# A four-layer transformer block on one core: x of the third layer kept in SBUF, and a final stage that stores each output row once

## What was changed

x of stage 3 gets eight buffers, one for each pair, in memory that lives to the end of the kernel (the unused tile `gap` is made smaller by as much), so that it is neither stored to `out` nor waits for a buffer. In stage 4 GpSimd adds beta to these buffers, a pair at a time. In stage 5 ScalarE takes the square root of the variance plus epsilon and VectorE its reciprocal, in place of GpSimd's power; for six of the pairs GpSimd adds x after VectorE's product with gamma; for pairs 3 and 6 VectorE does all of (z + shift) * gamma, and then times the scale plus x, in two scalar_tensor_tensor per chunk, and ScalarE's normalising step is left out. Every piece is stored to `out` once by a plain transfer. Left out below are renamings of `x2[j % 4]`, memsets and dropped waits on the old stores.

```diff
--- before.py
+++ after.py
@@ -146,6 +146,7 @@
         idxJ = G.sb("idxJ", [128, 4, E0], U32)
         wJ = G.sb("wJ", [128, 4, E0])
         mhalf = G.sb("mhalf", [128, 1])
+        epsb = G.sb("epsb", [128, 1])
 
         const_g = sig("const_pool")
 
...
@@ -1406,8 +1408,9 @@
         te = M6.sb("te", [128, 2, VISITS], I32)
         gam = M6.sb("gam", [128, D])
         bet = M6.sb("bet", [128, D])
+        x2 = M6.ring("x2", B // 2, [128, 4, D])
         M4 = Mem()
-        M4.sb("gap", [128, E1, 8, D])
+        M4.sb("gap", [128, 8, 4, D])
         firsts = M4.ring("firsts", 2, [128, 8, 5])
         before = M4.ring("before", 2, [128, 8, 5])
         carry = M4.sb("carry", [128, 8, 5])
@@ -1429,7 +1432,6 @@
         i8 = M4.sb("i8", [128, 4, 8], U32)
         po = M4.sb("po", [128, B // 2, 4, 2], U32)
         cn = M4.sb("cn", [128, 6, 8])
-        x2 = M4.ring("x2", 4, [128, 4, D])
         z3 = M4.ring("z3", 3, [128, 4, D])
         Q3 = M4.ring("Q3", 2, [128, 4, D])
         zT = M4.ring("zT", 2, [128, 2, 512])
@@ -1442,8 +1444,7 @@
         r3_ld, init_st, pad_st = sig("top2_w_loaded"), sig("slots_cleared"), sig("pads_cleared")
         sl_g, v_sl = sig("pool_empty_slots"), sig("dve_empty_slots")
         ct_ld = ring("ctxT_loaded", 2)
-        x2_ld = ring("x2_loaded", 4)
-        x3_st = ring("x3_stored", 4)
+        x2_ld = ring("x2_loaded", B // 2)
         z_st = ring("z_stored", 3)
         sx_st = sig("slots_written")
         pe_l1, v_l1, a_l1, g_l1 = sig("pe_linear"), sig("dve_linear"), sig("act_linear"), sig("pool_linear")
@@ -1604,11 +1605,11 @@
             def x_stats(j):
                 if j >= 2:
                     v.wait_ge(*a_l1.of("x+", 2 * j - 3))
-                v.wait_ge(*x2_ld[j % 4].of(j))
-                moments(sm3[j % 2][:, 1, :, :], x2[j % 4], "x", j)
+                v.wait_ge(*x2_ld[j].of(j))
+                moments(sm3[j % 2][:, 1, :, :], x2[j], "x", j)
 
             def add_attention(b):
-                x = x2[b // 2 % 4][:, chunks(b), :]
+                x = x2[b // 2][:, chunks(b), :]
                 v.wait_ge(*pe_l1.of("Q", b))
                 v.wait_ge(*a_l1.of("x+", b))
                 v.tensor_tensor(x, x, qb3.of(b)[:, :].rearrange("p (c d) -> p c d", c=2), ALU.add).then_inc(*v_l1.up("x3", b))
...
@@ -1904,10 +1905,7 @@
                 sp.dma_start(c3T[j % 2][:, :, :], A["ctxT"][:, pair_rows(j)].rearrange("(k p) t -> p k t", p=128)).then_inc(*ct_ld[j % 2].up(j, by=16))
 
             def x_in(j):
-                if j >= 4:
-                    sp.wait_ge(*x3_st[j % 4].of(j - 4))
-                    sp.wait_ge(*a_l1.of("z", 2 * j - 7))
-                sp.dma_start(x2[j % 4][:, :, :], by_chunk(dACC[pair_rows(j), :])).then_inc(*x2_ld[j % 4].up(j, by=16))
+                sp.dma_start(x2[j][:, :, :], by_chunk(dACC[pair_rows(j), :])).then_inc(*x2_ld[j].up(j, by=16))
 
             sp.wait_ge(*pe_ex.of("x", E0 - 1, 3))
             sp.wait_ge(*pe_ex.of("up", E0 - 2, 3, 1))
@@ -1924,8 +1922,6 @@
             ctxT_in(4)
             for i in STEPS:
                 if at(i) is not None:
-                    sp.wait_ge(*v_l1.of("x3", 2 * i + 1))
-                    sp.dma_start(by_chunk(out[pair_rows(i), :]), x2[i % 4][:, :, :]).then_inc(*x3_st[i % 4].up(i, by=16))
                     if i and at(i + 4) is not None:
                         ctxT_in(i + 4)
                     sp.wait_ge(*a_l1.of("z", 2 * i + 1))
...
@@ -2188,9 +2184,10 @@
                     gather(i + 3)
                 if i == 4:
                     g.wait_ge(*ln_ld.all())
-                if 0 <= i - 4 < B:
-                    g.dma_start(by_chunk(out[rows(i - 4), :]), bet[:, :].unsqueeze(1).to_broadcast([128, 2, D]), accum_op=ALU.add
-                                ).then_inc(*beta_st.up(i - 4, by=16))
+                    g.wait_ge(*a_l1.of("z", B - 1))
+                if 0 <= i - 4 < PAIRS:
+                    g.tensor_tensor(x2[i - 4][:, :, :], x2[i - 4][:, :, :], bet[:, :].unsqueeze(1).to_broadcast([128, 4, D]),
+                                    ALU.add).then_inc(*beta_st.up(i - 4))
                 for tt in reversed(blocks(i)):
                     g.wait_ge(*(v_t if tt == blocks(i)[-1] else a_t).of("yw", i))
                     if i and tt == blocks(i)[-1]:
@@ -2245,12 +2242,14 @@
         fsm = M8.ring("fsm", PAIRS, [128, 4, 16])
         zc = M8.ring("zc", PAIRS, [128, 4, D])
         nc_ = M8.ring("nc", 4, [128, 4, D])
-        xc = M8.ring("xc", 3, [128, 4, D])
-        ADDED = 2 * (PAIRS - 3)
         BY_ACT = (3, 6)
-        fz_ld, fx_ld = ring("moe_loaded", B), ring("x3_loaded", 3)
-        out_ad, out_st = ring("out_added", 8), sig("out_stored")
+        fz_ld = ring("moe_loaded", B)
+        out_st = ring("out_stored", 8)
         v_f, a_f, g_f = sig("dve_final"), sig("act_final"), sig("pool_final")
+
+        def free_nc(eng, b):
+            if b >= 8:
+                eng.wait_ge(*out_st[b % 8].of(b - 8))
 
 
         def dve_stage5(v):
@@ -2261,10 +2260,6 @@
 
             def stats(j):
                 s = fsm[j]
-                if j in BY_ACT:
-                    v.wait_ge(*a_f.of("squares", j))
-                    v.tensor_scalar(s[:, :, 9:10], s[:, :, 13:14], 1.0 / D, EPS, ALU.mult, ALU.add).then_inc(*v_f.up("v", j))
-                    return
                 for c in range(4):
                     if c % 2 == 0:
                         v.wait_ge(*fz_ld[2 * j + c // 2].of())
@@ -2274,35 +2269,50 @@
                 for c in range(4):
                     ins = v.bn_aggr(s[:, c, 6:8], s[:, c, 0:6])
                 ins.then_inc(*v_f.up("a", j))
-                v.wait_ge(*v_f.of("a", j))
-                v.tensor_scalar(s[:, :, 9:10], s[:, :, 7:8], EPS, None, ALU.add).then_inc(*v_f.up("v", j))
 
             def shift(j):
                 s = fsm[j]
-                v.wait_ge(*g_f.of("r", j))
-                mean, sign = (s[:, :, 11:12], 1.0) if j in BY_ACT else (s[:, :, 6:7], -1.0)
-                v.scalar_tensor_tensor(out=s[:, :, 10:11], in0=mean, scalar=sign, in1=s[:, :, 8:9],
-                                       op0=ALU.mult, op1=ALU.mult).then_inc(*v_f.up("b", j))
-
-            def scale(b):
+                v.wait_ge(*a_f.of("d", j))
+                v.reciprocal(s[:, :, 8:9], s[:, :, 9:10]).then_inc(*v_f.up("r", j))
+                if j not in BY_ACT:
+                    v.wait_ge(*v_f.of("r", j))
+                    v.scalar_tensor_tensor(out=s[:, :, 10:11], in0=s[:, :, 6:7], scalar=-1.0, in1=s[:, :, 8:9],
+                                           op0=ALU.mult, op1=ALU.mult).then_inc(*v_f.up("b", j))
+
+            def weigh(b):
                 n = nc_[b // 2 % 4][:, chunks(b), :]
                 v.wait_ge(*a_f.of("n", b))
                 v.tensor_tensor(n, n, gam[:, :].unsqueeze(1).to_broadcast([128, 2, D]), ALU.mult).then_inc(*v_f.up("g", b))
-                if b >= ADDED:
-                    v.wait_ge(*v_f.of("g", b))
-                    v.wait_ge(*fx_ld[(b - ADDED) // 2].all())
-                    v.tensor_tensor(n, n, xc[(b - ADDED) // 2][:, chunks(b), :], ALU.add).then_inc(*v_f.up("y", b))
+
+            def whole(j):
+                s, n = fsm[j], nc_[j % 4]
+                free_nc(v, 2 * j)
+                free_nc(v, 2 * j + 1)
+                for c in range(4):
+                    ins = v.scalar_tensor_tensor(out=n[:, c, :], in0=zc[j][:, c, :], scalar=s[:, c, 11:12], in1=gam[:, :],
+                                                 op0=ALU.add, op1=ALU.mult)
+                ins.then_inc(*v_f.up("centred", j))
+                v.wait_ge(*v_f.of("centred", j))
+                v.wait_ge(*v_f.of("r", j))
+                v.wait_ge(*beta_st.all())
+                for c in range(4):
+                    ins = v.scalar_tensor_tensor(out=n[:, c, :], in0=n[:, c, :], scalar=s[:, c, 8:9], in1=x2[j][:, c, :],
+                                                 op0=ALU.mult, op1=ALU.add)
+                    if c % 2:
+                        ins.then_inc(*v_f.up("y", 2 * j + c // 2))
 
             for j in range(PAIRS + 1):
-                if j < PAIRS:
+                if j < PAIRS and j not in BY_ACT:
                     stats(j)
                 if j == 1:
                     v.wait_ge(*ln_ld.all())
-                if j:
-                    scale(2 * j - 2)
-                    scale(2 * j - 1)
+                if j and j - 1 not in BY_ACT:
+                    weigh(2 * j - 2)
+                    weigh(2 * j - 1)
                 if j < PAIRS:
                     shift(j)
+                if j in BY_ACT:
+                    whole(j)
                 if j + 2 in BY_ACT:
                     negative_mean(j + 2)
 
@@ -2321,48 +2331,52 @@
                     ins = a.activation(banks[c].t[:, 0:256], zc[j][:, c, :], ACT.Square, bias=fsm[j][:, c, 11:12], accum_out=fsm[j][:, c, 13:14])
                 ins.then_inc(*a_f.up("squares", j))
 
+            def deviation(j):
+                s = fsm[j]
```

(67 more changed lines are left out.)

## The program it belongs to

```python
x = x + _L0_xattn_ref(_layernorm(x, axis=-1), ctx_1024, ctx_1024, ...)   # mLSTM attention
x = x + _L0_ffn_ref(_layernorm(x, axis=-1), ...)                         # 16 experts, top tokens of each, and a shared one
x = x + _L1_xattn_ref(_layernorm(x, axis=-1), ctx_1024)                  # masked linear attention
x = x + _L1_ffn_ref(_layernorm(x, axis=-1), ...)                         # 8 experts, top 2 of each token

def _L1_xattn_ref(Q, K):
    scores = jnp.einsum('btd,bsd->bts', K, K)
    mask = jnp.tril(jnp.ones((Lq, Lq), dtype=scores.dtype))
    return Q + jnp.einsum('bts,bsd->btd', scores * mask[None, :, :], Q)

def _L1_ffn_ref(x, Wg, bg, W1, b1, W2, b2, gamma, beta):
    ...
    y = jnp.einsum('bteh,ehd->bted', h, W2) + b2[None, None]
    out = jnp.einsum('bted,bte->btd', y, combine)
    return _layer_norm(x + out, gamma, beta)      # (r - mu) * rsqrt(var + 1e-5) * gamma + beta
```

## Baseline

| | us |
|---|---|
| median of 3 runs | 1306.05 |
| lowest and highest | 1305.92, 1315.34 |
| the profiled execution's own time | 1308.79 |
| its span in the profile | 1307.0 |

### One profiled run, no edit

One profiled execution on the slowest core, in us unless ns is written; L12 is line 12 of the kernel. 1 busy time (PEld: TensorE's weight loads), 2 busy tenths in 40 slices (PEclk: granted clock), 3 DMA queues, 4 the chain that ended last, 5 costly groups with the idle time before them and its releaser, 6 DMA issues.

```text
span 1307.0 us, 24046 instructions
## 1 busy us (share of the span) xinstructions
PE 1137.5 (87%) x8296; PEld 1047.4 (80%) x8296; DVE 920.0 (70%) x1964; ACT 805.7 (62%) x1611; POOL 650.7 (50%) x581
## 2 busy tenths in 40 slices
PE   3789999988879999999968961999999999999950
PEld 2678787877768888888867751999999999999950
DVE  5677787687666666666547635787888888888857
ACT  3756566643336655656536531778878878788846
POOL 2435433443255655566344774256565645445326
PEclk8658999999999999999988765999999999999985
DMA  6544332221345686676557542557776875555539
GB/s 213 189 147 150 135 137 101 95 83 48 121 145 165 162 236 171 188 193 190 113 122 243 172 131 71 170 130 169 178 171 142 180 187 143 140 150 151 142 86 240
DMA packets 145593, 199.35 MB, mean 153 GB/s; under 512 B 29025, under 2 KB 121313, under 8 KB 138433
## 3 DMA queue, kind: packets, MB, share of 16 engines
q1 hardware_dynamic: 109472, 154.53, 36.2%
q0 software_dynamic: 35040, 42.75, 19.2%
q10 hardware_dynamic: 960, 0.54, 0.1%
HBM read 147.24 MB, written 50.53 MB: 151 GB/s over the span
## 4 chain that ended last, share of the span: by engine, by line
PE 69%; DVE 12%; issue 5%; ACT 5%; POOL 4%; DMA 2%; another core or an unknown queue 1%; SPq 0%; DVEq 0%; ACTq 0%; POOLq 0%
PE quad L2011 17%; PE pb L2030 15%; PE quad L1200 12%; PE pb L1215 6%; PE quad L298 4%; PE pb L352 4%; PE pb L366 2%; DVE Dm L527 2%; PE pb L264 1%; PE quad L1992 1%; ACT Dm L839 1%; PE quad L1480 1%; POOL dACC L1346 1%; PE pb L1185 1%
## 5 line engine op out<-in xcount | busy, mean ns | idle before, releaser
L2198 POOL DMA_INDIRECT dOUT<-y,es x71 | 118.1, 1663 | 197.9 <-DVE y L2109 179.3
L2030 PE MATMUL pb<-wh,hh 128*128 128x256 f32 x568 | 164.2, 289 | 0.3 <-DVE hl L2096 0.2
L2030 PE MATMUL pb<-wh,hl 128*128 128x256 f32 x568 | 160.6, 283 | 0.0
L2030 PE MATMUL pb<-wl,hh 128*128 128x256 f32 x568 | 160.6, 283 | 0.0
L1346 POOL DMA_INDIRECT dACC<-ye,idxJ x64 | 100.3, 1567 | 103.6 <-ACT ye L1310 54.7
L2160 ACT ACTIVATE gl<-quad,b1c 128x256 f32<-128x256 f32 (+1 forms) x312 | 124.5, 450 | 14.4 <-PE quad L2011 11.0
L2011 PE MATMUL quad<-xh,wh 128*128 128x256 f32 (+1 forms) x624 | 125.6, 283 | 1.5 <-DVE xl L2083 1.5
L2011 PE MATMUL quad<-xh,wl 128*128 128x256 f32 (+1 forms) x624 | 125.5, 283 | 0.0
L2011 PE MATMUL quad<-xl,wh 128*128 128x256 f32 (+1 forms) x624 | 125.4, 283 | 0.0
L2078 DVE TENSOR_TENSOR wl<-W,wh 128x1024 fp32r<-128x1024 f32 x78 | 95.2, 1222 | 40.9 <-ACT wh L2131 27.4
L2096 DVE TENSOR_TENSOR hl<-gl,hh 128x512 fp32r<-128x512 f32 (+1 forms) x156 | 98.9, 641 | 29.5 <-ACT hh L2165 27.0
(11 more groups left out here) (290 smaller groups left out, 3297.5 us busy)
## 6 DMA issues: line engine op xcount, KB each, us to landing
w2r<-in_W SPq DMA_DIRECT2D x39, 1024.0 KB
MB<-dM SPq DMA_DIRECT2D x16, 1024.0 KB, 5.2
wraw<-in_Wg SPq DMA_DIRECT2D x16, 512.0 KB
wraw<-in_Wu SPq DMA_DIRECT2D x16, 512.0 KB
wraw<-in_Wd SPq DMA_DIRECT2D x16, 512.0 KB
W<-in_W SPq DMA_DIRECT2D x8, 1024.0 KB
b2c<-in_b SPq DMA_DIRECT2D x39, 128.0 KB
xp<-in_x SPq DMA_DIRECT2D x16, 256.0 KB, 5.1
```

Of the source, the lines that this page charges most:

```text
L2030: ins = pe.matmul(bank.t[:, 0:256], a_[s][:, c, 128 * tt:128 * tt + 128], b_[n % 3][:, 256 * c:256 * c + 256], start=half == 0 and m == 0, ...
L2198: g.indirect_dma_start(out=dOUT[:, :], out_offset=bass.IndirectOffsetOnAxis(ap=es[i % 6][:, tt, 1:2].bitcast(U32), axis=0), in_=y1[i % 2][ ...
```

## A guess before measuring

The prediction took TensorE to bound the stage of expert tiles, and saw most gain in the final stage, which no TensorE work covers: 0.5 + 1.5 + 3 - 1 = 4 us off 1306.05, 1302 us, between 1294 and 1309.

## Timing with the edit

The kernel now needs 1.8% more time.

| | before | after |
|---|---|---|
| median, us | 1310.69 (10 runs) | 1335.22 (10 runs) |
| lowest and highest | 1305.92, 1315.60 | 1330.65, 1338.45 |
| the profiled execution's own time | 1308.79 | 1339.54 |
| its span in the profile | 1307.0 | 1337.8 |

The ratio is 1.0185, with a 95% interval from 1.0162 to 1.0207: the kernel became slower by 24.5 us. The two profiled executions lie 30.8 us apart, and the trace divides that. The program splits each fp32 operand of a matmul into a high and a low part: xh and xl for a tile's rows, wh and wl for the weights, hh and hl for the hidden values. ScalarE mostly makes the high parts and VectorE the low ones. The first and the last matmul that reads xh bound the stage of expert tiles; the first load of zc, the rows for the final norm, begins the final stage.

What follows compares the result with a forecast made beforehand.

Steps and rivals of the forecast that it cites:

- Off the path: Stage of expert tiles: eight GpSimd additions, about 2.7 us each, 22 us in all, don't set the pace of busy TensorE.
- its price for a GpSimd addition: A 128x512 tensor_tensor on GpSimd takes 1366 ns; by that a 128x1024 addition takes about 2.7 us.
- the sum said 3.5 us less: Final stage: 1.5 us for VectorE's work and 3 us for its waits come off, 1 us comes back.
- 1 us was given back: Final stage: last addition moves from VectorE (0.69 us) to GpSimd (1.37), and GpSimd's adds lengthen some VectorE operations: 1 us back.
- 3 us were taken off for VectorE's waits: Final stage: short root and reciprocal replace eight GpSimd powers, and accumulating transfers stop competing with loads: 3 of 5 us idle.
- the stretch that the forecast counted: Final stage: from VectorE's first step on the sums of pair 3 to its last addition, 27.8 us, about 23 busy.
- 1.5 us were taken off for VectorE's work: Final stage: additions and gamma products leave VectorE, sixteen scalar_tensor_tensor come in; its work falls by only 1.5 us.
- 4.2 + 2.7 - 5.6: Final stage, VectorE: six final additions (4.2 us) and four gamma products (2.7) go; sixteen scalar_tensor_tensor (5.6) come.
- The sixteen accumulating transfers: Stage of expert tiles: these beta transfers go, but they didn't set its pace, with DMA at 0.62 and TensorE busy.
- Linear attention: There the store of x goes and x no longer waits for a free buffer: half a microsecond gained.
- the strongest way to the other side: Final stage: ScalarE table reloads or GpSimd's twelve additions slowing VectorE make some 1312 us; slower by over 1% got 0.04.
- Its other half: Final stage: sqrt shares no table with ScalarE's other functions, so it is reloaded around each of the eight roots.

## Afterwards

### Why the prediction was wrong

The forecast was 1302 us, between 1294 and 1309, and it gave 0.04 to slower by over 1%. The kernel took 1335.22 us beside 1310.69 us for the kernel before, a ratio of 1.0185 (1.0162 to 1.0207). Of the 33 us between forecast and time, 4.6 are the starting point: the forecast counted from 1306.05, the median of three executions, and that of ten is 1310.69. The rest is the change: 4 us less were expected, and 24.5 us more came.

**The main cause: GpSimd's additions stop VectorE.** While GpSimd adds two tensors in SBUF, a VectorE instruction with two inputs in SBUF makes no headway: in the eight cases of the stage of expert tiles it ended about its own length behind the addition. In the stage of expert tiles GpSimd now adds beta to x in eight additions of 128x1024, 2.5 us each. Beside each of them one VectorE row is drawn out. VectorE makes the low parts of the operands that are split in a high and a low part for the matmuls: hl of the hidden values, wl of the weights. Two hl, 1.3 us without the addition, take up to 3.5, and one wl, 1.2 us without it, takes 3.7. With these eight additions left out the stage of tiles fell from 459.2 to 441.5 us (440.9 before) and the ratio to 1.0081; the kernel before with eight such additions on an unused tile, and no other part of the change, took 1.0184 times its time (22.9 us of it in the stage of tiles; that it matches the 1.0185 of the whole change is chance). With all additions of GpSimd replaced by memsets that kept it busy as long, in the same places, the ratio was 1.0032 and the stage took 441.5 us. The Trainium skill, SBUF — State Buffer, section "Who interferes with whom", has the rule: a DVE instruction with two SBUF inputs contends with a GpSimd instruction that reads SBUF, and not with one that only writes it. The runs agree on both halves: 3.71 us instead of 1.22 beside an addition, 1.23 beside a memset.

**"Off the path" was the step that failed.** The forecast took 22 us of GpSimd work in the stage of tiles as free, since TensorE was busy 254.93 of 255 us there. GpSimd's own time was free indeed, as the memsets show (it was busy 127.64 us of the 255). But TensorE waits for the low parts that VectorE makes, and VectorE was busy 83% of that stretch (210.67 of 255 us). In the kernel before TensorE never stood between 860 and 990 us; in the kernel after it stood mostly for a wl (engine, line, what it waited for, us in total, times, longest):

```profile
PE pb L2026 <- DVE wl L2074: 7.7, 5, 2.9
```

The eight stops, some 2.1 us each, summed to about 17 us on VectorE, and the stage became 18.3 us longer.

**The trace of the kernel before already showed it.** The forecast took its price for a GpSimd addition from 32 additions of 128x512 in the first stage. Beside one of them a VectorE product of 128x512 with two SBUF inputs took 1.43 us; its median is 0.69:

```profile
281.40 1.43 DVE L555 TENSOR_TENSOR hh<-Oo,nn 128x512 f32<-128x512 f32 x1
281.00 1.27 POOL L1015 TENSOR_TENSOR hls<-gf,hhs 128x512 fp32r<-128x512 f32 x1
```

A tensor_scalar of 128x256, with one tensor as input, took 1.29 to 1.38 us beside six others, instead of 0.41. So VectorE instructions with two inputs aren't the only ones that are held. A VectorE instruction of 128x512 with one of its two inputs in PSUM overlapped such additions 18 times and never took over 0.69 us.

**TensorE paid for the stop twice.** One of the eight, in windows of the kernel after:

```profile
888.00:892.00 4.00, 3.66 (x31) 3.49 (x30) 3.12 (x4) 3.94 (x9) 3.39 (x3) 1.00 0.46 49
892.00:896.00 4.00, 1.10 (x10) 0.86 (x8) 3.97 (x3) 3.85 (x8) 2.72 (x2) 0.87 0.30 55
896.00:900.00 4.00, 4.00 (x19) 4.00 (x20) 3.91 (x5) 0.00 (x0) 0.00 (x0) 0.50 0.68 178
900.00:904.00 4.00, 4.00 (x29) 4.00 (x29) 1.39 (x4) 1.99 (x4) 1.16 (x1) 0.77 0.29 119
904.00:908.00 4.00, 4.00 (x36) 4.00 (x35) 3.22 (x5) 2.78 (x6) 3.35 (x3) 1.00 0.54 65
```

(Columns: window, its length, busy us and instructions of PE, PEld, DVE, ACT and POOL, the granted clock, DMA share, GB/s.) TensorE stood 2.9 us for the wl that the addition at 892.39 us held up. Then the granted clock was 0.50, that is 1.2 GHz, and only 19 matmuls fit into 4 us instead of 36; about 6 us after the restart it was 1.00 again. Over the 150 us with additions, 10.0 us went in standing and about 7.4 us in the lower clock. Not every stop did this: the two that hit a wl cost TensorE 2.9 us of standing each, the other six 4.2 us together. Behind the one at 909.83 us TensorE had no gap, and the clock stayed at 1.00.

**In the final stage the sum said 3.5 us less, and it took 10.7 us more** (from the first load to the end, 51.4 instead of 40.7). Three terms were wrong. (VectorE's part is the time from its first statistics to its last instruction.)

- 1 us was given back for VectorE operations that GpSimd's additions lengthen and for the slower last addition. With the twelve additions of x left out the stage took 42.5 us, so they cost 8.9 us. Of that, VectorE's part explains 5.7 us (42.8 instead of 37.1): three products with gamma of 1.6 us instead of 0.69, three steps on four elements a partition of 1.02 us instead of 0.17, and two groups of four scalar_tensor_tensor of 2.64 us instead of 1.64. Another 1.3 us is the last addition on GpSimd before the last store. The last 2.0 us lie behind the issue of that store: the program ends 4.6 us after it, but 2.6 us after it without the additions and in the kernel before. With memsets at the end it is 4.6 us too, so this part has to do with GpSimd's late work and not with SBUF. The trace shows what it is: GpSimd's last step in the program is an instruction named DRAIN. In the kernel after (its duration in ns, then its start in us):

```profile
L90 POOLq DRAIN  x1: 5712/5712/5712, 1331.8 to 1331.8; - x1
```

  It ends 4.4 us behind GpSimd's last instruction (1333.13 us) and 2.0 us behind the DRAIN of SyncE, which stands behind the waits for the stores. In the kernel before GpSimd's last instruction ended at 1299.27 us, and its DRAIN was over 3 us ahead of SyncE's.
- 3 us were taken off for VectorE's waits. Without any addition they rose, from 7.9 to 10.3 us (35.5 us with 27.6 busy before; 37.1 with 26.8 busy). In the stretch that the forecast counted, from pair 3 on, they rose from 5.6 to 8.7 us. Root and reciprocal do shorten each pair's chain: the wait for GpSimd's power, 3.5 us, became 1.1 us of waiting for the root. But at pairs 3 and 6, which VectorE now does alone, it stands 2.18 us in front of the products of the pair ahead (0.65 and 0.68 before), because ScalarE takes the squares and the root first. ScalarE in turn had nothing to do for 7.75 us at each of these pairs in the kernel after.
- 1.5 us were taken off for VectorE's work; the forecast's own terms, 4.2 + 2.7 - 5.6, make 1.3. Without the additions it fell from 27.6 to 26.8 us, right in direction and 0.8 us in size. The sixteen scalar_tensor_tensor of 128x256, put at 0.35 us each, took 0.41: 6.6 us in sum and not 5.6.

**What held.** The sixteen accumulating transfers that are gone brought nothing in the stage of tiles: 440.9 us before, 440.9 without any GpSimd addition. Linear attention gained nothing that can be seen beside its spread: the stage of tiles began between 813.1 and 821.9 us in the traces of the kernels with the change of linear attention, at 815.7 in that of before. And the strongest way to the other side was named by half. GpSimd's additions slowing VectorE did it, but it was looked for in the final stage alone, at 1.3 us for each of eight places, while the larger part lay where the kernel seemed to be all TensorE. Its other half, tables of ScalarE loaded again around each root, didn't come true: in the timeline the squares of ScalarE start before the row of the root ahead of them has ended, with no gap for a load. ScalarE loads a table once for the whole final stage, 1.28 us from 1278.17 us, while it waits for the rows anyway.

### What to carry to other kernels

- "GpSimd is half idle" says nothing on whether an addition there is free. Ask what VectorE runs beside it: if it has instructions with two SBUF inputs that somebody waits for, count the whole length of GpSimd's addition as a stop of VectorE (here up to 1 us more, see below), and then of whoever waits for it. Here eight additions of 2.5 us cost 18 us in a stage in which GpSimd had over 40% of its time to spare.
- A transfer that accumulates looks wasteful, but all that the sixteen took of a compute engine was their issue on GpSimd, 1.37 us each and 22 us in sum, as much as the additions. Moving their arithmetic onto the engine took it from where it cost nothing to where it cost 18 us.
- Look for the long rows of a group in the trace that is there. A group's greatest time at twice its median, with an instruction of another engine beside it, shows such a stop before any kernel is changed.
- To tell a busy engine from a contended memory path, replace the instruction by others of the same length in sum that don't read (memsets), and look at the rows of the other engine.

### What was not expected of the hardware

- VectorE can be held up although its row starts first. At 892.12 us it began a wl, GpSimd's row began at 892.39, and the wl still took 3.71 us instead of 1.22; in the kernel before with eight additions one that began 1.1 us ahead took 4.67 us. The same page of the Trainium skill, SBUF — State Buffer, section "SBUF: two separate sides", says that whichever of the two starts first gets the shared ports for the whole instruction; by the starts that the profile records, that isn't so for these rows, though GpSimd's rows are rough and its hold may begin ahead of them. In the kernel after, other rows agree with it: five wl that began 0.9 to 1.0 us ahead of an addition, and three products with gamma that began 0.16 to 0.26 us ahead, took no longer than alone.
- A small VectorE instruction is held up as well: one of 128x4 elements took 1.02 us instead of 0.17.
- The program ended 4.6 us after GpSimd's last compute instruction in the four traces in which that instruction came late (1333.13 us of 1337.8 in the kernel after). Its DRAIN ended 4.4 us behind that instruction in all four, whether it was an addition or a memset, and the kernels whose last work is on VectorE ended 2.0 us sooner behind their last store.
- A memset on GpSimd of 128x1024 fp32 took 0.97 us and one of 128x512 0.53 us, while an addition of the same sizes took 2.5 and 1.26 us.
